# Layer 2's residual moved from VectorE to TensorE and ScalarE, with the rank product ahead of the output projection

**Profile.** One profiled execution on the slowest core, in us unless ns is written; L12 is line 12 of the kernel. 1 busy time (PEld: TensorE's weight loads), 2 busy tenths in 40 slices (PEclk: granted clock), 3 DMA queues, 4 the chain that ended last, 5 costly groups with the idle time before them and its releaser, 6 DMA issues. The chain is left out here.

```text
span 6380.2 us, 97770 instructions
## 1 busy us (share of the span) xinstructions
PE 5726.3 (90%) x24940; PEld 1842.9 (29%) x24940; DVE 5240.8 (82%) x6585; ACT 4349.7 (68%) x6882; POOL 4956.1 (78%) x3376
## 2 busy tenths in 40 slices
PE   5999999999999999999999999868888888888878
PEld 2222222222222222222222222223333333333335
DVE  7777777777777777777777777559999999999986
ACT  3777766777767677777677777666666666666633
POOL 2888887888888888888788888627877877877851
PEclk8999999999999999999999999979999999999989
DMA  1000000000000000000000000014444444444421
GB/s 64 0 1 1 0 1 1 1 1 0 1 1 0 2 0 1 1 0 1 1 0 1 0 0 1 4 54 141 143 141 145 143 142 143 142 144 141 146 77 53
DMA packets 80501, 293.39 MB, mean 46 GB/s; under 512 B 6725, under 2 KB 8560, under 8 KB 79728
## 3 DMA queue, kind: packets, MB, share of 16 engines
q1 hardware_dynamic: 78988, 289.68, 13.2%
q10 hardware_dynamic: 1252, 0.64, 0.0%
HBM read 279.81 MB, written 10.49 MB: 45 GB/s over the span
## 5 line engine op out<-in xcount | busy, mean ns | idle before, releaser
L373 POOL TENSOR_TENSOR prob_sums<-prob_sums,probs 128x512 f32<-128x512 f32 x2560 | 3255.4, 1272 | 534.8 <-ACT probs L511 358.0
L511 ACT ACTIVATE probs<-scores,qk_scale 128x512 f32<-128x512 f32 x4096 | 2497.6, 690 | 985.3 <-PE scores L572 961.0
L401 DVE TENSOR_REDUCE block_max<-ring 128x1 f32<-128x512 f32 x4096 | 2602.8, 685 | 620.9 <-PE ring L551 611.6
L551 PE MATMUL ring<-k_stack,q_stack 96*128 96x512 f16 x4096 | 1570.1, 389 | 124.7 <-DVE k_stack L412 82.1
L1204 POOL TENSOR_TENSOR l_state_c<-l_state,l_bc_rows 128x1024 f32<-128x1024 f32 x512 | 1203.7, 2360 | 401.3 <-DVE l_state L1166 396.5
L585 PE MATMUL out_acc<-probs,v_tiles 128*32 128x512 f32 x8192 | 1478.9, 606 | 38.6 <-POOL prob_sums L373 30.1
L572 PE MATMUL scores<-q_stack,k_stack 98*128 (+1 forms) x4096 | 1404.5, 384 | 39.4 <-DVE q_stack L422 22.1
L586 PE MATMUL out_acc<-probs,ones_sq 128*1 128x512 f32 x2560 | 1308.1, 592 | 0.0
L1166 DVE TENSOR_TENSOR_SCAN l_state<-l_decay,l_h_in 128x1024 f32<-128x1024 f32 x512 | 1170.1, 2285 | 16.6
L984 PE MATMUL l_y_acc<-l_state_c,l_ident 128*128 128x512 f32 x2048 | 1023.2, 634 | 178.4 <-POOL l_state_c L1204 178.3
L1096 ACT ACTIVATE l_decay<-l_delta,l_A 128x504 f32<-128x504 f32 x1024 | 669.7, 706 | 377.4 <-DVE l_state L1166 229.4
(11 more groups left out here) (220 smaller groups left out, 3956.0 us busy)
## 6 DMA issues: line engine op xcount, KB each, us to landing
l_bc_rows<-l_bc_dram SPq DMA_DIRECT2D x256, 1024.0 KB, 5.1
x_all<-in_x SPq DMA_DIRECT2D x4, 2048.0 KB, 15.0
out<-out_tile SPq DMA_DIRECT2D x32, 256.0 KB, 2.0
l_bc_dram<-l_bc_rank SPq DMA_DIRECT2D x32, 64.0 KB, 4.9
conv_wt<-in_l_wt SPq DMA_DIRECT2D x1, 576.0 KB, 22.6
conv_wr<-in_l_wr SPq DMA_DIRECT2D x1, 576.0 KB, 3.6
qk_w<-in_qk_w ACTq DMA_DIRECT2D x1, 256.0 KB
l_w_in<-in_l_w_in SPq DMA_DIRECT2D x1, 256.0 KB
```

The source lines that it names most:

```text
L373: nc.gpsimd.tensor_tensor(PA[:, q, :], src(0) if i == 0 else PA[:, q, :], src(e), ALU.add).then_inc(sum_done, 1)
L401: nc.vector.reduce_max(M8[:, n % DT, n // DT:n // DT + 1], bank, AX.X).then_inc(free, 1)
L511: nc.scalar.activation(P[:, j % NP, k, :], S[:, 2 * (j % 2) + k, :], ACT.Exp, scale=t.qk_scale[:, 1:2]).then_inc(exp_done, 1)
L551: m = nc.tensor.matmul(bank, QS[nh % 2][0:96, bass.ds(nc_ * CH + (n % DT) * 128, 128)], KS[nh % 2][0:96, (n // DT) * CH:(n // DT + 1) * CH ...
```

**Starting point.**

- time, median of 3 (lowest to highest): 6379.6 us (6378.76 to 6379.66)
- profiled execution: its own time, its span: 6382.09 us, 6380.2 us
- TensorE busy over the span: 5726.3 us (90%)
- VectorE: 5240.8 us (82%)
- GpSimd: 4956.1 us (78%)
- ScalarE: 4349.7 us (68%)
- mean granted TensorE clock: 0.965

**Reference program.**

```python
tn = layer_norm(t)
xi, z = split(tn @ W_in + b_in)
xc = silu(causal_conv(xi))
dbl = xc @ W_x                                  # rank part dr, Bm, Cm
delta = softplus(dr @ dt_w + dt_b)
# over the 64 tokens of a window:
#   h = exp(delta * A) * h + (delta * xc) * B ;  y = sum over states of h * C
y = (ys + xc * D) * silu(z)
out = y @ W_out + b_out                         # back to images
return out + x                                  # the residual
```

**Change tried.** The residual is no longer added by VectorE. `project_out` adds one product of the identity with the chunk of `X` to the PSUM accumulation, and ScalarE copies the sum back into `X` at unit 4, in place of VectorE's addition. The rank product goes from unit 5 to unit 3, ahead of the output projection, into the other bank of `PF`; its copy on ScalarE goes from unit 6 to unit 3, and the delta product from unit 6 to unit 5. The gate stays on VectorE.

```diff
             def front(q, v, back):
+                if v == 3:
+                    pe.wait_ge(zs_done, zs.value(1))
+                    for h in range(DH):
+                        m = nc.tensor.matmul(PF[0:BCR + DTR, 1, :], w_bcr[:, h, :], XC[:, q, h, :], start=(h == 0), stop=(h == DH - 1))
+                    m.then_inc(bc_mm, 1)
+                    zs.n += DH
                 if v == 5:
+                    pe.wait_ge(zs_done, zs.value())
                     if back:
                         pe.wait_ge(added, ad.next())
-                    else:
-                        pe.wait_ge(zs_done, zs.value())
-                    for h in range(DH):
-                        m = nc.tensor.matmul(PF[0:BCR + DTR, 0, :], w_bcr[:, h, :], XC[:, q, h, :], start=(h == 0), stop=(h == DH - 1))
-                    m.then_inc(bc_mm, 1)
-                if v == 6:
                     pe.wait_ge(bc_copied, bcc.next())
...
-            def project_out():
+            def project_out(n):
                 nc.tensor.matmul(PF[:, 0, :], out_b[:], ones_row[:], start=True, stop=False)
+                nc.tensor.matmul(PF[:, 0, :], ident[:], windows(X[:, cols(n)]).rearrange("p h n w -> p n h w"), start=False, stop=False)
                 for h in range(DH):
                     m = nc.tensor.matmul(PF[:, 0, :], w_out[:, h, :], YG[:, h, :], start=False, stop=(h == DH - 1))
...
                     if v == 3:
                         if more:
-                            zs.n += DH
+                            front(1 - q, v, back)
                         if back:
                             pe.wait_ge(zs_done, zs.value())
-                            project_out()
+                            project_out(i - 1)
...
-                if v == 6:
+                if v == 3:
                     act.wait_ge(bc_mm, bcm.next())
-                    nc.scalar.copy(BCD[0:BCR + DTR, :], PF[0:BCR + DTR, 0, :]).then_inc(bc_copied, 1)
+                    nc.scalar.copy(BCD[0:BCR + DTR, :], PF[0:BCR + DTR, 1, :]).then_inc(bc_copied, 1)
...
+            def residual(n):
+                act.wait_ge(op_mm, opm.next())
+                nc.scalar.copy(windows(X[:, cols(n)]), by_window(PF[:, 0, :])).then_inc(added, 1)
...
                         decays(1 - q, v + 2 - UNITS)
+                    if v == 4 and back:
+                        residual(i - 1)
...
-            def residual(n):
-                dve.wait_ge(op_mm, opm.next())
-                xc = windows(X[:, cols(n)])
-                nc.vector.tensor_tensor(xc, xc, by_window(PF[:, 0, :]), ALU.add).then_inc(added, 1)
...
-                    if v == 4 and back:
-                        residual(i - 1)
...
             gate(1)
-            residual(NCH - 1)
```

More of the change, by code:

```diff
@@ L1011, in chunk @@
                         accumulate(UNITS - 2 + v)
-                    if more:
+                    if more and v != 3:
                         front(1 - q, v, back)
@@ L1028, in _ @@
             pe.wait_ge(gated, gt.next())
-            project_out()
+            project_out(NCH - 1)
         @block.scalar
@@ L1033, in _ @@
             cen, var, vln, cvm, zm, bcm, dpm, ab, ex, pls, dld, scf = (Tally() for _ in range(12))
-            dxd, hbd, lsd, gt = Tally(), Tally(), Tally(), Tally()
+            dxd, hbd, lsd, gt, opm = Tally(), Tally(), Tally(), Tally(), Tally()
             act.wait_ge(zeroed, ZEROED)
@@ L1118, in _ @@
             chunks(act, chunk, [(cen, 1), (var, 1), (vln, 1), (cvm, DH), (zm, DH), (bcm, 1), (dpm, 1), (ab, 1), (ex, 1), (pls, 1), (dld, 1),
-                                (scf, UNITS), (dxd, 1), (hbd, UNITS), (lsd, 1), (gt, 1)])
+                                (scf, UNITS), (dxd, 1), (hbd, UNITS), (lsd, 1), (gt, 1), (opm, 1)])
+            residual(NCH - 1)
         @block.vector
@@ L1132, in _ @@
             bcl = [Tally() for _ in range(RING)]
-            hbd, da, scn, hcf, accd, opm = Tally(), Tally(), Tally(RING), Tally(), Tally(RING), Tally()
+            hbd, da, scn, hcf, accd = Tally(), Tally(), Tally(RING), Tally(), Tally(RING)
             def normalise():
@@ L1175, in _ @@
             chunks(dve, chunk, [(rsd, 1), (dtx, 1), (hbd, UNITS), (da, UNITS), (scn, UNITS), (hcf, UNITS),
-                                (accd, UNITS), (opm, 1)] + [(t, 16 * GR // RING) for t in bcl])
+                                (accd, UNITS)] + [(t, 16 * GR // RING) for t in bcl])
             gate(1)
-            residual(NCH - 1)
         @block.gpsimd
```

**Predicted.** The prediction took VectorE's queue as the bound in layer 2. Its terms, -14.3 - 3 + 1 - 0.5, sum to -16.8 us, giving 6363 us, 6356 to 6370 in 8 cases of 10.

**Effect.** The kernel needs nearly the same time, 0.24% less.

The kernel takes 6365.6 us (median of 12 runs, 6361.6 to 6368.4) against 6379.6 us before (12 runs beside them): a ratio of 0.9976, 95% interval 0.9967 to 0.9985. That is 14 us faster. The profiled execution spans 6366.0 us.

A forecast was written before the change was run, and what follows sets the result against it.

The forecast's parts named there:

- The price of the slot: In layer 2's loop, taking the residual off VectorE gives back 0.46 us per chunk; thirty-one give 14.3 us.
- The room on TensorE and ScalarE: In the loop both have room for an identity product, about 1.1 us, and a copy, about 0.7 us.
- the forecast's own rival: In layer 2, TensorE turns into the bound; each chunk loses 0.6 us net, ending at about 6398 us; slower: 0.06.
- The earlier rank product: In the loop, accumulations behind it start about 3 us later, but the state ring's four buffers cover that.
- The wait in front of the residual: Over layer 2, VectorE waited 4.5 us before the residual for the output projection; 3 us counted as gained.
- The tail: After the last gate, the identity product lies on the path: +1 us.
- The front ahead of the loop: Before the loop, the first front may gain half a microsecond.

**Why the prediction was right, and which of its steps missed.**

The main cause of the 14 us is that VectorE, which was the bound in layer 2, has one instruction less per chunk. Before, it was busy 570 of 580 us there; from first to last scan the layer took 1892.2 us and takes 1877.8 us now. The 31 units that held the residual (a unit is the stretch from one scan to the next) took 125.4 us together, and 31 ordinary units take 111.0 us; the units with a gate (141.7 us in both traces) and those with a normalisation (122.0 and 121.9 us) did not change. With the residual moved and the order of the rank product left as it was, the kernel took 6366.0 us, as the whole change does; with an idle instruction of the residual's shape put back on VectorE, it took 6378.0 us.

The forecast was 6363 us, 6356 to 6370, and the kernel took 6365.6 us. Its steps, one by one:

- **The price of the slot: right in size, its reason only in part.** The forecast took the difference of two units in the timeline, 4.04 - 3.58 = 0.46 us, and not the 0.66 us that the instruction is shown to last; its reason was that the residual fills a gap that VectorE otherwise leaves between a scan and the next product. Thirty-one times 0.46 is 14.3 us; the scans came 14.4 us closer. With 0.66 us the slots would have come to 20.5 us. That gap, in which the product waits for the scan, is only 0.03 us long, so it explains 0.03 of the 0.20 us by which the slot is cheaper than the instruction. The rest is overlap: the residual begins at 5235.78, 0.08 us ahead of the recorded end of the scan before it (5233.57 + 2.29), and the next product begins 0.09 us ahead of the residual's own end (5235.78 + 0.66). That product, before:

```profile
5236.35 1.22 DVE L1159 TENSOR_TENSOR l_h_in<-l_bc_rows,l_delta_x 128x1024 f32<-128x1024 f32 x1
```

  The Trainium skill, "VectorE: DVE Perf Modes", section "The DRAIN you can't avoid", says that the next Vector instruction does not start until the pipeline of the one before is empty, and that one that is not held starts earlier. The starts ahead of the recorded end agree with the latter; no run here shows when the pipeline is empty.
- **The room on TensorE and ScalarE: right.** TensorE got 1.1 us per chunk, and even two more identity products on top of it (another 2 us per chunk) moved the scans by 1.8 us over the whole layer. So TensorE, shown busy 86% of the time and by the forecast's own rival nearly the bound, was not the bound. ScalarE's copy takes 0.59 us, where the forecast had 0.7. The Trainium skill, "Perfetto Trace Analysis", section "Identifying the Most-Contended Engine", calls the busy share a fair measure of how close VectorE is to its limit, and no good one for TensorE. For VectorE this case agrees: at 98% (570 of 580 us), a slot of 0.46 us taken out or put back showed in the time. For TensorE no run here decides it: with two more identity products it was busy 90% of the same stretch (521 of 580 us) and cost the scans those 1.8 us.
- **The earlier rank product: rightly taken as no cost and no gain in the loop, but only together with the move.** The forecast said that the accumulations behind it start about 3 us later, and that the four buffers of the state ring cover it. The first of them now starts 12.9 us after the start of the gate, where it started 10.2 us after it before (medians over the chunks), and first to last scan takes 1877.8 us with the new order and without it. By itself, with the residual left on VectorE, the new order made the kernel slower, 6396.0 us against 6382.1 us: the projection ends later, and VectorE stands waiting for it 17.6 us in the loop. With the residual on ScalarE that wait falls on an engine that has room.
- **The wait in front of the residual: mis-sized.** VectorE stood idle 4.5 us in all in front of the residual, and the forecast counted 3 of them as gained. The two rows behind that sum, before, are these:

```profile
4761.81 0.69 DVE L1147 TENSOR_TENSOR x_all<-x_all,l_front 128x512 f32 x1 [0.16 <-PE l_front L990]
...
6175.47 0.69 DVE L1147 TENSOR_TENSOR x_all<-x_all,l_front 128x512 f32<-128x512 f32 x1 [4.29 <-PE l_front L990]
```

  Only 0.16 us lay in the loop. The other 4.29 us are the wait of the very last chunk for its projection, with nothing left to overlap, and whichever engine writes the residual has to wait there. The step failed in taking most of a group's total as gain without looking at which of its 31 instructions had waited; without it the forecast would have been 6366 us, which is what was measured. That it would have met the time to the microsecond is in part luck: the code ahead of and behind layer 2, which was not touched, differs by +2.0 and -1.0 us between the two traces, and the kernel before took 6379.6 us in one set of runs and 6382.1 us in another.
- **The tail: right by itself, and hidden in this pair of traces.** The forecast was +1 us for the identity product after the last gate; the tail, from the last scan to the first weights of layer 3, shrank from 15.8 to 15.5 us. With the move alone it grew to 16.8 us, by just that 1 us. In the trace of the whole change the output projection behind the identity product ran 1.3 us faster, as the section on the hardware shows.
- **The front ahead of the loop: the size met, the cause not shown.** The forecast was half a microsecond gained; from the first normalisation to the first scan it is 36.9 us where it was 37.4. It was 37.5 us with the move alone and 38.1 us with the new order alone (the residual left on VectorE), each in one execution, so what gave the half microsecond stays open.

**What to carry to other kernels.**

Price an instruction on a saturated engine by the time from one neighbour's start to the next, with it and without it, and not by its own length: here 0.46 us and not 0.66. Before a group's idle time is counted as gain, see whether it is spread or one long wait at the end. An order that costs nothing when an engine with slack does the waiting can cost as much as the whole gain (here 14 us) when the bound engine does it.

**What the runs showed of the hardware.**

The four TensorE instructions of the last output projection took 3.15 us before and 1.88 us in the kernel after, the same instructions on the same shapes. The timelines, before and then after, and below each the granted clock of that time as a share of full speed (the column ahead of the last two):

```profile
6172.28 3.15 PE L990 MATMUL l_front<-l_y_gated,l_w_out 128*128 128x512 f32 x4
```

```profile
6174.00:6176.00 2.00, 1.43 (x2) 0.00 (x0) 0.53 (x1) 0.00 (x0) 0.00 (x0) 0.50 0.00 0
```

```profile
6160.39 1.88 PE L992 MATMUL l_front<-l_y_gated,l_w_out 128*128 128x512 f32 x4
```

```profile
6160.30:6162.40 2.10, 1.97 (x5) 0.57 (x3) 0.00 (x0) 0.10 (x1) 0.00 (x0) 1.00 0.00 0
```

Before, the clock had fallen to its lower level, 1.2 GHz, by the end of the projection, and after it stayed at 2.4 GHz. The engine had done much the same in both, the identity product apart: accumulations after a wait of 1.6 us, and a wait of 1.3 us for the gate. So 1.3 us of the tail hang on the level of the clock there, more than the 1 us that the identity product adds. The same four instructions took 3.17 us with the move alone and 3.44 us with the new order alone, and 1.88 us in the whole change with an idle VectorE instruction in the residual's place or with two more identity products per chunk. In these six traces, one of each kernel, they ran at the higher level in the three kernels that have both parts of the change, and fell to the lower one in the three that have not. Whether this is the change's doing or chance is not shown; what decided it was not tried.
